# Clustered attention: row maxima turned four units earlier, one row copied and spread by DMA, search masks on ScalarE

## The reference, cut to the stage that changes

The change lies in one stage, an attention whose queries are clustered. A token takes its cluster's softmax row, except at the 32 keys that its cluster likes most, where it has a softmax of its own, scaled by the mass of those keys.

## Time and profile before

| | |
|---|---|
| median of three runs | 1457.47 us (1457.38 to 1458.06) |
| the profiled execution, its own time | 1458.13 us |
| span of the profiled execution | 1456.4 us |
| TensorE matmul, busy | 940.9 us (65%) |
| VectorE, busy | 952.9 us (65%) |
| ScalarE, busy | 396.6 us (27%) |
| GpSimd, busy | 159.0 us (11%) |
| chain that ended last, by engine | PE 42%, DVE 36%, ACT 7%, issue 7% |
| all DMA, mean | 17 GB/s |

### The profile page before, as it was taken

The page is one execution under the profiler, slowest core; times in us unless marked ns, Lnnn a source line. Parts: engine busy times, 40 slices in busy tenths (PEclk is TensorE's granted clock), DMA queues, the critical chain, the costliest instruction groups (busy, mean ns, idle before and its releaser), DMA issues.

```text
span 1456.4 us, 16396 instructions
## 1 busy us (share of the span) xinstructions
PE 940.9 (65%) x5640; PEld 601.5 (41%) x5653; DVE 952.9 (65%) x2347; ACT 396.6 (27%) x805; POOL 159.0 (11%) x183
## 2 busy tenths in 40 slices
PE   5720552001423668888888855488888899999778
PEld 2310220001211367877887823332225355555445
DVE  3989853855467478898888889866635354444322
ACT  4300000000012112222222221146653555554212
POOL 3000212000002480000000050000001000000154
PEclk9865766555555767798778775599998999999789
DMA  3000002011000022000000041000007100000020
GB/s 115 1 0 0 0 0 23 0 24 21 1 1 0 1 59 29 0 0 0 0 0 0 1 60 27 15 0 1 1 0 216 7 1 1 0 1 0 4 68 16
DMA packets 37511, 25.28 MB, mean 17 GB/s; under 512 B 14287, under 2 KB 33423, under 8 KB 37331
## 3 DMA queue, kind: packets, MB, share of 16 engines
q1 hardware_dynamic: 36243, 23.05, 7.6%
q0 software_dynamic: 1216, 1.59, 0.4%
HBM read 17.71 MB, written 5.73 MB: 16 GB/s over the span
## 4 chain that ended last, share of the span: by engine, by line
PE 42%; DVE 36%; ACT 7%; issue 7%; POOL 3%; DMA 3%; another core or an unknown queue 1%; POOLq 0%; DVEq 0%; SPq 0%; ACTq 0%
PE banks L1104 9%; PE banks L1880 4%; PE banks L1536 2%; DVE arena L1229 2%; PE banks L1908 2%; PE banks L1475 2%; PE banks L1087 2%; DVE arena L632 2%; PE banks L2228 2%; DVE arena L396 2%; DVE arena L1679 2%; PE banks L1918 2%; DVE arena L1678 2%; PE banks L1519 2%; DVE arena L1219 1%
## 5 line engine op out<-in xcount | busy, mean ns | idle before, releaser
L1104 PE MATMUL banks<-arena 128*128 128x100 f32 x1408 | 227.8, 334 | 4.8 <-DVE arena L1219 2.9
L1104 PEld LDWEIGHTS banks<-arena 128*128 128x128 f32 x1408 | 216.0, 245 | 8.7 <-DVE arena L1208 4.1
L2023 DVE TENSOR_REDUCE arena<-banks 128x1 f32<-128x589 f32 x64 | 49.4, 772 | 112.2 <-PE banks L1881 112.1
L587 PE MATMUL banks<-arena 32*32 32x1 f32 x152 | 19.8, 197 | 135.9 <-DVE arena L671 135.9
L1708 DVE TENSOR_REDUCE arena<-banks 128x2 f32<-128x1024 f32 x64 | 76.1, 1222 | 39.1 <-PE banks L1475 39.1
L1229 DVE TENSOR_TENSOR_SCAN arena<-arena 128x400 f32<-128x400 f32 x88 | 89.9, 1022 | 3.0
L115 POOL TENSOR_TENSOR rstd<-rstd,minus_half 128x8 f32<-128x8 f32 x7 | 11.6, 1652 | 726.8 <-DVE rstd L103 551.3
L1152 ACT ACTIVATE arena<-banks 128x400 f32<-128x400 f32 x88 | 44.3, 503 | 158.4 <-PE banks L1104 157.1
L1628 ACT ACTIVATE arena<-banks 128x512 f32<-128x512 f32 x128 | 67.0, 606 | 36.4 <-PE banks L1519 25.7
L587 PEld LDWEIGHTS banks<-arena 32*32 32x32 f32 x152 | 13.4, 135 | 143.1 <-issue 110.8
L1880 PE MATMUL banks<-arena 128*128 128x512 f32 x128 | 68.1, 615 | 6.5 <-ACT arena L1949 5.5
(11 more groups left out here) (458 smaller groups left out, 1922.1 us busy)
## 6 DMA issues: line engine op xcount, KB each, us to landing
w_m<-in_L_ffn_W_dram SPq DMA_DIRECT2D x2, 2048.0 KB, 11.7
arena<-in_L_ffn_W_dram SPq DMA_DIRECT2D x8, 256.0 KB, 5.3
clus_parts<-arena SPq DMA_DIRECT2D x1, 1536.0 KB, 5.2
w_m<-clus_parts SPq DMA_DIRECT2D x12, 128.0 KB
arena<-clus_parts SPq DMA_DIRECT2D x12, 128.0 KB
w_xWkv<-in_L_xattn_Wkv_dram SPq DMA_DIRECT2D x1, 1024.0 KB
arena<-moe_sorted SPq DMA_DIRECT2D x1, 967.5 KB, 5.9
moe_sorted<-arena SPq DMA_DIRECT2D x1, 960.0 KB, 9.2
```

The costliest lines, as they stand in the source:

```text
L1104: ins = pe.matmul(out[:, four * 4 * CL:(four + 1) * 4 * CL], code[:, 2 * four + late, t], spread[:, p.b, 2 * four + late, :], start=True, ...
L2023: own(dve.tensor_reduce(A["max"][:, u:u + 1], flat[u % 2], AX.X, ALU.max))
```

```diff
--- before.py
+++ after.py
@@ -1373,6 +1373,8 @@
 LOGIT_RING = 4
 SCORES = 2 * H * B
 ENTRIES = 1 + 4 * GB
+LAG, MAX_AT = 13, 9
+AHEAD = 2 * (8 + MAX_AT - LAG)
 PACKS = 12 + 4
 Q_PARTS, K_PARTS = (0, 0, 0, 1, 1, 2), (0, 1, 2, 0, 1, 0)
 
@@ -1438,14 +1440,14 @@
     for b in range(B):
         pe.wait_ge(s(f"clus_packed{b}"), 16 * PACKS)
         pe.wait_ge(s(f"clus_bias_packed{b}"), 16 * 4 * QUADS)
-    for n in range(SCORES + 2 * 6):
+    for n in range(SCORES + LAG + 3):
         if n < SCORES:
             scores(pe, m, n)
         if n < 8 and n % 2:
             based(pe, m, n // 2)
-        s8 = n - 9
-        if s8 >= 0 and s8 % 8 == 0 and s8 < SCORES:
-            max_turned(pe, m, s8 // 8)
+        s8 = n - LAG
+        if n >= MAX_AT and (n - MAX_AT) % 8 == 0 and n - MAX_AT < SCORES:
+            max_turned(pe, m, (n - MAX_AT) // 8)
         if 0 <= s8 < SCORES:
             by_key(pe, m, 2 * s8)
             by_key(pe, m, 2 * s8 + 1)
@@ -1487,16 +1489,24 @@
     ins.then_inc(m.sem("clus_based"), 1)
 
 
-def turned_bank(m, quad, n):
-
-    return m.bank[4 + (ENTRIES * quad + n) % 3]
-
-
-def turned_free(pe, m, quad, n):
-
-    at = ENTRIES * quad + n
-    pe.wait_ge(m.sem("clus_p"), max(at - 2, ENTRIES * quad + 1)) if n else pe.wait_ge(m.sem("clus_p"), at - 2) if at else \
-        pe.wait_ge(m.sem("clus_base"), 3)
+def max_entry(quad):
+
+    return ENTRIES * quad - (4 * GB - AHEAD) if quad else 0
+
+
+def key_entry(quad, r):
+
+    return ENTRIES * quad + 1 + r + (1 if r >= AHEAD and quad + 1 < B * QUADS else 0)
+
+
+def turned_bank(m, at):
+
+    return m.bank[4 + at % 3]
+
+
+def turned_free(pe, m, at):
+
+    pe.wait_ge(m.sem("clus_p"), at - 2) if at > 2 else pe.wait_ge(m.sem("clus_base"), 3)
 
 
 def max_turned(pe, m, quad):
@@ -1504,9 +1514,10 @@
     s = m.sem
     mparts = m.A["mparts"].bitcast(BF16).rearrange("p (ring g n) -> p ring g n", ring=2, g=GB)
     pe.wait_ge(s("clus_max_parts"), quad + 1)
-    turned_free(pe, m, quad, 0)
+    turned_free(pe, m, max_entry(quad))
+    out = turned_bank(m, max_entry(quad)).bitcast(BF16)
     for g in range(GB):
-        ins = pe.transpose(turned_bank(m, quad, 0).bitcast(BF16)[0:32, g * P:(g + 1) * P], mparts[:, quad % 2, g, :], m.identb[:, :])
+        ins = pe.transpose(out[0:32, g * P:(g + 1) * P], mparts[:, quad % 2, g, :], m.identb[:, :])
     ins.then_inc(s("clus_less_max"), 1)
 
 
@@ -1515,8 +1526,11 @@
     quad, k, j = r // (4 * GB), r // 4 % GB, r % 4
     b, h = quad // QUADS, quad % QUADS * 4 + j
     QK = packed_bf16(m, b)
-    turned_free(pe, m, quad, 1 + r % (4 * GB))
-    pe.matmul(turned_bank(m, quad, 1 + r % (4 * GB)), QK[:, 1, h, k * P:(k + 1) * P], QK[:, 0, h, :], start=True, stop=True
+    at = key_entry(quad, r % (4 * GB))
+    if r % (4 * GB) == 0:
+        pe.wait_ge(m.sem("clus_max_spread"), 16 * (quad + 1))
+    turned_free(pe, m, at)
+    pe.matmul(turned_bank(m, at), QK[:, 1, h, k * P:(k + 1) * P], QK[:, 0, h, :], start=True, stop=True
               ).then_inc(m.sem("clus_less_max"), 1)
 
 
@@ -1530,7 +1544,7 @@
         pe.wait_ge(s("clus_base"), 2 * B)
     elif k == 0:
         pe.wait_ge(s("clus_sums"), quad)
-    pe.wait_ge(s("clus_p"), ENTRIES * quad + 1 + 4 * (k + 1))
+    pe.wait_ge(s("clus_p"), key_entry(quad, 4 * k + 3) + 1)
     for j in range(4):
         at = ((b * GB + k) * H + quad % QUADS * 4 + j) * 2 * DH
         ins = pe.matmul(m.bank[7][BLOCK * j:BLOCK * (j + 1), :], A["vw"][:, at:at + BLOCK], pT[:, n % 3, j, :],
@@ -1591,14 +1605,28 @@
             act.wait_ge(s("clus_u"), u)
         act.activation(A["restT"], bank[2], ACT.Copy).then_inc(s("clus_restT"), 1)
 
+    bias = A["bias"].bitcast(BF16).rearrange("p (ring k) -> p ring k", ring=2)
+
+    def masked(u):
+
+        rest = A["rest"][:, (u % 2) * N:(u % 2 + 1) * N]
+        act.wait_ge(s("clus_picked"), u + 1)
+        if u >= 2:
+            act.wait_ge(s(f"clus_bias_packed{u % 2}"), 16 * 4 * (u // 2))
+        act.activation(bias[:, u % 2, :], rest, ACT.Copy, scale=MASKED, bias=MASKED).then_inc(s("clus_bias"), 1)
+        act.wait_ge(s("clus_bias"), u + 1)
+        act.activation(rest, rest, ACT.Relu, scale=A["zinv"][:, u:u + 1]).then_inc(s("clus_rest"), 1)
+
     for u in range(B * QUADS):
         act.wait_ge(s("clus_cs_max"), u + 1)
         if u >= 2:
-            act.wait_ge(s("clus_rest"), u - 1)
+            act.wait_ge(s("clus_picked"), u - 1)
         act.activation(A["e"][:, (u % 2) * N:(u % 2 + 1) * N], logit_bank(m, u), ACT.Exp, scale=SM_SCALE, bias=A["stat"][:, u:u + 1],
                        accum_out=A["stat"][:, 8 + u:9 + u]).then_inc(s("clus_cs_exp"), 1)
         if u:
+            masked(u - 1)
             turned(u - 1)
+    masked(B * QUADS - 1)
     turned(B * QUADS - 1)
     act.wait_ge(s("clus_restT"), B * QUADS)
 
@@ -1615,19 +1643,24 @@
         act.wait_ge(s("clus_av"), GB * (quad + 1))
         act.activation(sums[:, quad, :], bank[7], ACT.Copy).then_inc(s("clus_sums"), 1)
 
+    def max_row(quad):
+
+        row = packed_bf16(m, quad // QUADS)[96:P, 0, quad % QUADS * 4, :]
+        act.wait_ge(s("clus_less_max"), max_entry(quad) + 1)
+        act.activation(row, turned_bank(m, max_entry(quad)).bitcast(BF16)[0:32, 0:N], ACT.Copy).then_inc(s("clus_p"), 1)
+
+    max_row(0)
     for quad in range(B * QUADS):
-        rows = packed_bf16(m, quad // QUADS)[96:P, 0, quad % QUADS * 4:quad % QUADS * 4 + 4, :]
-        act.wait_ge(s("clus_less_max"), ENTRIES * quad + 1)
-        act.activation(rows, turned_bank(m, quad, 0).bitcast(BF16)[0:32, 0:N].unsqueeze(1).to_broadcast([32, 4, N]), ACT.Copy
-                       ).then_inc(s("clus_p"), 1)
         for r in range(4 * GB):
-            k, j = r // 4, r % 4
+            k, j, at = r // 4, r % 4, key_entry(quad, r)
+            if r == AHEAD and quad + 1 < B * QUADS:
+                max_row(quad + 1)
             if j == 0 and GB * quad + k >= 3:
                 act.wait_ge(s("clus_av"), GB * quad + k - 2)
-            act.wait_ge(s("clus_less_max"), ENTRIES * quad + 1 + r + 1)
-            act.activation(pT[:, (GB * quad + k) % 3, j, :], turned_bank(m, quad, 1 + r), ACT.Exp, scale=SM_SCALE
+            act.wait_ge(s("clus_less_max"), at + 1)
+            act.activation(pT[:, (GB * quad + k) % 3, j, :], turned_bank(m, at), ACT.Exp, scale=SM_SCALE
                            ).then_inc(s("clus_p"), 1)
-            if quad and r == 5:
+            if quad and r == 4:
                 summed(quad - 1)
     summed(B * QUADS - 1)
 
@@ -1657,7 +1690,6 @@
         dve.tensor_tensor(centq[:, b, :].rearrange("p (h c) -> p h c", h=H), t.rearrange("p (h c) -> p h c", h=H),
                           m.blk8[:, ::DH].unsqueeze(2).to_broadcast([P, H, CP]), ALU.mult).then_inc(s("clus_centq"), 1)
     dve.wait_ge(s("clus_centq"), B)
-    bias = A["bias"].bitcast(BF16).rearrange("p (ring k) -> p ring k", ring=2)
     stat, top = A["stat"], A["top"][:, 0:TOP]
 
     def largest(u):
@@ -1681,11 +1713,7 @@
         own(dve.reciprocal(A["zinv"][:, u:u + 1], stat[:, 8 + u:9 + u]))
         own(dve.tensor_reduce(A["mass"][:, u:u + 1], top, AX.X, ALU.add))
         own(dve.tensor_tensor(A["mass"][:, u:u + 1], A["mass"][:, u:u + 1], A["zinv"][:, u:u + 1], ALU.mult))
-        if u >= 2:
-            dve.wait_ge(s(f"clus_bias_packed{u % 2}"), 16 * 4 * (u // 2))
-        dve.tensor_scalar(bias[:, u % 2, :], rest, 0.0, MASKED, ALU.is_ge, ALU.mult).then_inc(s("clus_bias"), 1)
-        dve.wait_ge(s("clus_bias"), u + 1)
-        dve.tensor_scalar(rest, rest, 0.0, A["zinv"][:, u:u + 1], ALU.max, ALU.mult).then_inc(s("clus_rest"), 1)
+        dve.sem_inc(s("clus_picked"), 1)
     dve.wait_ge(s("clus_pool_done"), SLOTS_READY)
     dve.wait_ge(s("clus_u"), B * QUADS)
     um = A["um"].rearrange("p (what b n) -> p what b n", what=2, b=B)
@@ -1711,7 +1739,7 @@
             x = mx[:, quad % 2]
             dve.wait_ge(s("clus_s_max"), n + 1)
             if quad >= 2:
-                dve.wait_ge(s("clus_less_max"), ENTRIES * (quad - 2) + 1)
+                dve.wait_ge(s("clus_less_max"), max_entry(quad - 2) + 1)
             own(dve.tensor_scalar(x, x, -1.0, None, ALU.mult))
             for k in range(2):
                 own(dve.tensor_copy(mparts[:, quad % 2, :, :, k], x))
@@ -1756,6 +1784,10 @@
         for j in range(4):
             sp.dma_start(packed(m, b)[0:BLOCK, 1, 4 * quad + j, :], bias[BLOCK * j:BLOCK * (j + 1), u % 2, :]
                          ).then_inc(s(f"clus_bias_packed{u % 2}"), 16)
+    for quad in range(B * QUADS):
+        rows, h = packed(m, quad // QUADS)[96:P, 0], quad % QUADS * 4
+        sp.wait_ge(s("clus_p"), max_entry(quad) + 1)
+        sp.dma_start(rows[:, h + 1:h + 4, :], rows[:, h:h + 1, :].to_broadcast([32, 3, N // 2])).then_inc(s("clus_max_spread"), 16)
 
 
 def perc_sync(sp, m):
```

## The result

The changed kernel takes 1433.45 us in the median (1430.93 to 1437.65) against 1457.43 us (1452.67 to 1458.06): a ratio of 0.9842, 95% interval 0.9817 to 0.9866, 24.0 us less by the medians. The profiled execution of the changed kernel has a span of 1435.9 us; in it the stages ahead of the search happened to end 2.25 us later than in that of before, so stretches are compared here and not ends.

A forecast was written before the change was run, and what follows sets the result against it. VectorE's chain of waits bounded the search; in the loop no engine was full, and the row copy stood on the chain each quad. Search -6, quads -17.5, later keys +4 gave -19.5 us: 1438 us, 8 times in 10 between 1428 and 1449.

The forecast's parts named there:

- the copy off the chain: Loop of scores and keys: ScalarE's 1.87 us row copy, on the chain once per quad, leaves it with the empty pipeline behind.
- The quads: Loop of scores and keys: a quad falls from 15.1 to 12.6 us, 2.5 us less in each of seven, -17.5 us.
- what I had meant to keep: In each quad of the loop, about 1 us stays for splitting the maxima and for the store of the sums.
- The later start of the keys: Loop: keys start four units later, scores alone meanwhile at 1.22 us of VectorE each; at most +4.9 us, taken as +4.
- The search: Search for the 32 largest: two masks move to ScalarE, about 0.87 us less in seven units, last 0.4 us later; about -6 us.
- The way to a slower end: Loop: if the spread lands late, every quad waits for row, DMA and cold pipeline, about 1.5 us more than before; 1468 us.

## Why the prediction was right, and which term was too small

The forecast was 1438 us, between 1428 and 1449, and the kernel took 1433.45 us (0.9842, interval 0.9817 to 0.9866).

The main cause of the gain is that TensorE no longer waits in each of the eight quads for ScalarE's copy of the row maxima. The copy of four rows had taken 1.86 us between the turned maxima and the quad's first key block, and TensorE had waited 2.0 to 2.2 us there each time; it now has no such wait, and the loop, from the first scores to the second merge, is 130.54 us instead of 148.88 us. To take the copy away from there needed the earlier turn (the lead) and the shorter copy together. Of the loop's 18.34 us, 5.66 us are TensorE's clock, which had fallen behind some of the waits.

- **Two halves that need each other.** I had argued that the copy off the chain is the gain, and that the DMA, which spreads one copied row to the other heads, only has to land in time. With the lead alone, four rows still copied by ScalarE, the loop took 140.43 us. With the one-row copy and the DMA but no lead, it took 156.87 us, longer than before the change. So the lead is worth 8.45 us with the long copy and 26.3 us with the short one; the short copy with its DMA costs 8.0 us without the lead and saves 9.9 us with it. ScalarE's idle time hid none of a longer copy: with the lead alone the copy was 1.28 us longer and a quad took 1.27 us more, because ScalarE works in order, and TensorE's next key block waited 0.95 us for a bank that ScalarE had yet to empty.
- **The quads, the term that was mis-sized.** I took 15.1 us for a quad before and 12.6 us after, over seven quads: -17.5 us. A quad takes 12.39 us after, and the keys, from the first key block to the second merge, lost 21.75 us. I had read the 15.1 us as one wait on top of undisturbed units. Three of the seven took about 16.2 us, the others 13.0 to 15.0 us: behind four of the eight waits TensorE ran its products with the values at half clock (1.82 to 1.94 us for eight of them instead of 1.06 to 1.07). The eighth quad, which I left out, had the copy and the half clock as well. With TensorE's waits filled by matmuls whose result is thrown away, nothing else changed, the three long quads took 14.67 us each and the loop before the change took 143.22 us: 5.66 us of its 148.88 us were the clock.
- **The rest of the loop's gain,** 12.7 us from 143.22 down to 130.54 us, is told from idle time and not from a run for each part. The eight waits add up to 16.4 us in front of the key blocks, and the keys start 3.41 us later, which would leave 13.0 us. But TensorE's products had also waited 0.6 us in seven quads for the store of a quad's sums, 4.0 us in all, a part of what I had meant to keep (about 1 us in each quad). The change moves that store one exponential earlier, and this wait is gone. The move was not run alone, so how the 12.7 us divide stays open.
- **The later start of the keys,** four units of scores, was taken at +4 us with at most +4.9 us; it is +3.41 us. It has a price that I did not see: with scores alone TensorE was busy for 2.00 of the 4 us from 962 us on, and the first key blocks behind them ran at a granted clock of 0.58 for 3.7 us. No run shows what this costs.
- **The search** for the 32 largest was taken at -6 us: 0.87 us in seven units, and 0.4 us back at the last. A unit lost 0.73 us, since VectorE idles 0.15 us where it now signals ScalarE, and the last unit's masks gave 0.5 us back: -4.58 us. With the two masks back on VectorE and nothing else, the search took 73.73 us against 69.18 us and the loop stayed within 0.3 us.
- **The sum** came nearer than its largest term: by the stretches of the traces it is -22.9 us where I had -19.5 us, because the search, forecast 1.4 us too large, made up for part of the 4.25 us that the quads were too small. That part is luck.
- **The way to a slower end**, a spread that doesn't land in time, did not come: the DMA lands 2.2 us after its issue, 1.5 us ahead of the first quad's keys and 3.1 us or more ahead of the others', and nobody waits for it. With the lead taken away that case came true, at 1462.64 us (ratio 1.0057, interval 1.0034 to 1.008) where I had priced 1468 us for it with the later start added.

What stays open is why only four of the eight waits were followed by half clock. The spans of TensorE's idle time were alike (2.0 to 2.2 us), and no run separates them. With the DMA and no lead, where TensorE waited 2.8 to 3.2 us in each quad, products at half clock stood behind six of the eight waits. One trace of each kernel was read.

## What to carry to other kernels

A small operation on the chain that two in-order engines share has two prices: the latency of what waits for it, and its length on its engine while a short ring stands full. Move it ahead of its use and shorten it; here one alone gave less than half of the loop's gain, and the other alone a loss. When TensorE waits about two microseconds in every round, look at the granted clock and at the longest duration of one form behind the wait, since part of the price may stand there (here 5.66 us of a loop of 148.88 us).

## What the runs showed of the hardware

- Eight times TensorE was idle for about 2 us between busy stretches. Behind four of these waits stood stretches with a granted clock of 0.51 to 0.64, most of such a stretch at the lower level of 1.2 GHz, and 0.94 to 1.00 in the stretch after. Such a stretch also came without a wait of that length: in the changed kernel one at 0.58 stood behind 4 us in which TensorE was busy for 2.00 us and never idle for 1 us at a time. Filled with matmuls whose result is thrown away, the eight waits left the clock at 1.00, and the kernel was faster for it (1450.8 us against 1455.34 us). The Trainium skill, "TensorE: Matmul & The Clock Gate", section "HAM oscillation — how this bites in real kernels", describes a loop whose waits for data put the next burst of matmuls at half clock. The trace agrees in kind only: there the waits are for DMA, about 3 to 5 us long, and every burst is slow; here they were about 2 us, for another engine, and four of eight bursts were slow.
- ScalarE's two mask operations, both 128 x 512, took 629 ns with constants for scale and bias and 722 ns with a scale for each partition. The Trainium skill, "ScalarE: Activation LUTs", section "What ACT_TABLE_LOAD costs", gives about 93 ns for each operand that holds one value per partition; the trace agrees, with 93 ns. The last unit of the search pays for both operations, which VectorE did in 0.43 and 0.48 us.
- A wait of 8.92 us in the chain of the kernel before, put down to "another core or an unknown queue", was none of these. In the timeline TensorE was at the first merge in its program's order (8.03 us from 1073.88), with the next key blocks behind it. The changed kernel has the same stop, somewhat shorter (7.13 us of merge, ScalarE idle for 7.35 us):

```profile
1073.88 8.03 PE L1550 MATMUL banks<-arena 128*128 128x512 f32 x16
...
1081.96 0.59 PE L1519 MATMUL banks<-arena 128*128 128x512 bf16 x2
...
1082.22 1.08 ACT L1628 ACTIVATE arena<-banks 128x512 f32<-128x512 f32 x2 [9.00 <-remote]
```
